# Relative attention: raw scores in pairs of key tiles on two halves of TensorE's rows, a third bank for exact scores, key queries laid by transfers

### What does this kernel compute?

```python
q = split_heads(lin(x, Wq, bq))
k = split_heads(lin(x, Wk, bk))
v = split_heads(lin(x, Wv, bv))
r = jnp.arange(L)
idx = r[None, :] - r[:, None] + (MAX_LEN - 1)
rel = rel_emb[idx]
qk = jnp.einsum('bhld,bhrd->bhlr', q, k) / np.sqrt(HEAD_DIM)
qk = qk + jnp.einsum('bhld,lrd->bhlr', q, rel)
att = jax.nn.softmax(qk, axis=-1)
out = jnp.einsum('bhlr,bhrd->bhld', att, v)
```

### What was edited?

Raw scores: the high halves of four heads' keys (4 x 16 rows) of key tile c stand on rows 0 to 63, those of key tile c + 4 on rows 64 to 127 (`KT2`), and the table of relative rows likewise (`RS2`). A call of `raw` fills both banks of `rel_max_ps`, alternating between the halves. Each half takes 4 matmuls for the keys, 128 columns wide, and 8 for the table, 64 wide. Exact scores have three banks instead of two; the row of maxima and the turned maxima share one bank. Key queries are no longer masked by VectorE: transfers put each head's queries into buffers that were cleared once (`QK`, `QK2`), so a block of queries has 28 transfers instead of 6, and the keys of a batch 14 instead of 6. The order of raw and exact tiles in a step changes to two exact tiles after a pair, and VectorE takes the raw tiles in that order.

```diff
+QL, QB = 2, 3
...
-        pz = s.banks("score_ps", 2)
+        pt = s.banks("turn_ps", 1)
+        pz = s.banks("score_ps", 3)
...
+                for i in range(2):
+                    for hh in range(4):
+                        r = 64 * i + D * hh
+                        engine.dma_start(KT2[r:r + D, b], kd[HI, :, b * S + i * S // 2:b * S + (i + 1) * S // 2].rearrange(
+                            "(g f d) t -> f d g t", f=4, d=D)[hh]).then_inc(key_loaded[b], 16)
...
+                    for r in range(8):
+                        sp.dma_start(Q2[r * D:(r + 1) * D, :, lay_at:lay_at + P], of(HI)).then_inc(q_loaded, 16)
+                        sp.dma_start(QK2[r * D:(r + 1) * D, r % 4::4, at:at + P], of(HI)[:, r % 4::4, :]).then_inc(q_loaded, 16)
                     for r in range(6):
-                        sp.dma_start(Q[r * D:(r + 1) * D, :, at:at + P], qd[QPARTS[r % 3], :, tok:tok + P].rearrange(
-                            "(h d) t -> d h t", d=D)).then_inc(q_loaded, 16)
+                        sp.dma_start(Q[r * D:(r + 1) * D, :, lay_at:lay_at + P], of(QPARTS[r % 3])).then_inc(q_loaded, 16)
+                        sp.dma_start(QK[r * D:(r + 1) * D, r // 3::2, at:at + P], of(QPARTS[r % 3])[:, r // 3::2, :])\
+                            .then_inc(q_loaded, 16)
...
+                def raw(n, c):
+
+                    u, b = n % 2, n // STEPS
+                    at = LB * (n % (QT * QB))
+                    first = RT * n + 2 * c
+                    if c == 0:
+                        pe.wait_ge(raw_laid, n + 1)
+                    if first >= 2:
+                        pe.wait_ge(raw_free, first)
+                    banks = [pm[:, i, :] for i in range(2)]
+                    for g in range(NH // 4):
+                        for i in range(2):
+                            rows = slice(64 * i, 64 * i + 64)
+                            nc.tensor.matmul(banks[i][:, 4 * g * LB:4 * (g + 1) * LB], KT2[rows, b, g, c * P:(c + 1) * P],
+                                             QK2[rows, 4 * g:4 * g + 4, at:at + LB], start=(g == 0), stop=False)
+                    for j in range(0, LB, 4):
+                        x = place(n, c, j)
+                        for i in range(2):
+                            rows = slice(64 * i, 64 * i + 64)
+                            last = nc.tensor.matmul(banks[i].rearrange("p (h l) -> p h l", l=LB)[:, :, j:j + 4],
+                                                    RS2[rows, x:x + P], q4[rows, u, j // 4],
+                                                    start=False, stop=(j == LB - 4))
+                            if j == LB - 4:
+                                last.then_inc(raw_ready, 1)
...
+                def step(t, u):
                     n = QT * t + u
...
+                    out = lambda *tiles: [pv_tile(t, n, rt) for rt in tiles] if u == QT - 1 else None
+                    if n + 1 < N:
+                        raw(n + 1, 2)
+                    score(n, 0)
+                    score(n, 1)
+                    if n + 1 < N:
+                        raw(n + 1, 3)
+                    score(n, 2)
+                    score(n, 3)
+                    out(0)
+                    if n + 1 < N:
+                        turn(n + 1)
+                    score(n, 4)
+                    out(1)
+                    if n + 2 < N:
+                        raw(n + 2, 0)
+                    score(n, 5)
+                    out(2)
+                    if n + 1 < N:
+                        row(n + 1)
+                    score(n, 6)
+                    out(3)
+                    if n + 2 < N:
+                        raw(n + 2, 1)
+                    score(n, 7)
+                    out(4, 5, 6, 7)
...
+                for m in range(QB):
+                    nc.vector.memset(QK2[:, :, m * P:(m + 1) * P], 0.0).then_inc(blank, 1)
+                    nc.vector.memset(QK[:, :, m * P:(m + 1) * P], 0.0).then_inc(blank, 1)
...
                 def step(t, u, before=None):
 
                     n = QT * t + u
...
+                    if n + 1 < N:
+                        take(n + 1, 4, 5)
+                    if n + 2 < N:
+                        lay_raw(n + 2)
+                    if n + 1 < N:
+                        take(n + 1, 6, 7)
+                        peaks(n + 1)
+                    for rt in CAST:
+                        cast(n, u, rt)
+                    if before is not None:
+                        norm(before, 3 * before)
+                    if n + 2 < N:
+                        take(n + 2, 0, 1)
+                        lay(n + 2)
+                        take(n + 2, 2, 3)
```

More of the change, by code:

```diff
@@ L865, with __init__ @@
     WRAP = 512
-    def __init__(self, nc, k, s, rel, RS, half, quarter):
-        self.nc, self.k, self.rel, self.RS, self.half, self.quarter = nc, k, rel, RS, half, quarter
+    def __init__(self, nc, k, s, rel, RS, RS2, half, quarter):
+        self.nc, self.k, self.rel, self.RS, self.RS2, self.half, self.quarter = nc, k, rel, RS, RS2, half, quarter
+        self.groups = s.sb("rel_groups", [P, 8], F32)
         self.ps = s.banks("rel_ps", 2)
@@ L889, in sync @@
                 x = AHEAD * LB + 1 + l
[L890 to L894, removed]
+                sp.dma_start(RS[r:r + D, x:RW], parts[:, hl, 0:2 * S - 1 - l]).then_inc(self.placed, 16)
+        for i in range(2):
+            for l in range(4):
+                r, x = 64 * i + D * l, AHEAD * LB + 4
+                sp.dma_start(self.RS2[r:r + D, x:RW2], parts[:, HI, 3 + i * S // 2 - l:RW2 + i * S // 2 - AHEAD * LB - 1 - l])\
+                    .then_inc(self.placed, 16)
     def wait_placed(self, sp):
-        sp.wait_ge(self.placed, 10 * 16)
+        sp.wait_ge(self.placed, 14 * 16)
     def gpsimd(self, pool):
-        quarter, half, masks = self.quarter, self.half, self.masks
+        half, masks = self.half, self.masks
         pool.memset(self.RS[0:RK], 0.0).then_inc(self.cleared, 1)
         pool.memset(self.RS[RK:RK + 1], 1.0)
-        pool.memset(quarter[:], 1.0).then_inc(masks, 1)
+        pool.memset(half[:], 1.0).then_inc(masks, 1)
         pool.wait_ge(masks, 1)
[L905 to L914, removed]
         pool.affine_select(out=half[:, 0:1], in_=half[:, 0:1], compare_op=ALU.is_ge, fill=0.0,
@@ L987, in relative_attention, with load_keys @@
         CAST = (3,)
+        LOADS = 16 * 28
+        N = NB * QT
         with nc.Block() as block:
-            def load_keys(engine, b, groups):
-                for r in groups:
+            def load_keys(engine, b):
+                for i in range(2):
[3 more added lines that the diff above has]
+                            "(g f d) t -> f d g t", f=4, d=D)[hh]).then_inc(key_loaded[b], 16)
+                for r in range(6):
                     half_of, i = r // 3, r % 3
@@ L1001, in _ @@
                     if m >= 1:
-                        sp.wait_ge(q_loaded, 96 * m)
+                        sp.wait_ge(q_loaded, LOADS * m)
                     if m >= QB:
-                        sp.wait_ge(laid, QT * (m - QB + 1))
-                    at, tok = m % QB * P, m * P
+                        sp.wait_ge(keyed, QT * (m - QB + 1))
+                    else:
+                        sp.wait_ge(blank, 2 * (m + 1))
+                    if m >= QL:
+                        sp.wait_ge(laid, QT * (m - QL + 1))
+                        sp.wait_ge(raw_laid, QT * (m - QL + 1))
@@ L1009, in _ @@
                     if m == 1:
-                        load_keys(sp, 1, range(6))
-                sp.wait_ge(q_loaded, 96 * NB)
-                sp.sem_inc(q_loaded, 96)
+                        load_keys(sp, 1)
+                sp.wait_ge(q_loaded, LOADS * NB)
             @block.tensor
             def _(pe):
[L1016 to L1030, removed]
@@ L1032, in raw, with place @@
-                def raw(t, n, u, rt, b):
+                def place(n, rt, j):
+                    return S + AHEAD * LB - LB * (n % STEPS) + rt * P - j
+                def raw(n, c):
[14 more added lines that the diff above has]
+                        x = place(n, c, j)
+                        for i in range(2):
+                            rows = slice(64 * i, 64 * i + 64)
[4 more added lines that the diff above has]
+                                last.then_inc(raw_ready, 1)
@@ L1033, in raw, with score @@
+                def score(n, rt):
+                    u, b = n % QT, n // STEPS
+                    at = LB * (n % (QT * QB))
                     if rt == 0:
                         pe.wait_ge(laid, n + 1)
[L1035 to L1040, removed]
                         pe.wait_ge(row_ready, n + 2)
@@ L1042, in score @@
                     pe.wait_ge(full_ready, RT * n + rt + 1)
[L1043 to L1047, removed]
+                    bank = pz[:, (RT * n + rt) % 3, :]
+                    for g in range(NH // 2):
+                        last = nc.tensor.matmul(bank[:, 2 * g * LB:2 * (g + 1) * LB], KT[0:RK, b, g, rt * P:(rt + 1) * P],
```

(116 more changed lines are left out.)

78 lines of the change are left out of this document (21 added, 57 removed).

### What did one profiled run look like?

How to read it: one execution, slowest core, us unless ns; L and a number is a source line. 1 busy time by engine, 2 the same in 40 slices (tenths; PEclk the granted TensorE clock), 3 DMA queues, 4 the chain that set the end, 5 groups by cost and what they waited for, 6 DMA issues and landing times. The chain is left out here.

```text
span 2174.2 us, 82513 instructions
## 1 busy us (share of the span) xinstructions
PE 1817.7 (84%) x34824; PEld 1481.0 (68%) x34824; DVE 1515.8 (70%) x2883; ACT 1204.7 (55%) x2137; POOL 1160.2 (53%) x1009
## 2 busy tenths in 40 slices
PE   4998749999999999999722877999999517999998
PEld 3555449999999999999621555777778514666665
DVE  5776648887788888778545886999996684444444
ACT  3223317777677777777524666888885441232222
POOL 1222218888788888878510345777773121444443
PEclk8999859999999999999867988999999856999999
DMA  3000370000000000000110242111110220000001
GB/s 112 0 0 1 108 89 14 16 12 12 12 11 12 19 12 12 4 5 5 46 56 11 52 99 83 43 58 39 58 39 2 80 82 1 1 0 0 0 0 39
DMA packets 95582, 67.56 MB, mean 31 GB/s; under 512 B 63976, under 2 KB 84120, under 8 KB 95304
## 3 DMA queue, kind: packets, MB, share of 16 engines
q1 hardware_dynamic: 94372, 61.72, 10.5%
q10 hardware_dynamic: 932, 1.66, 0.6%
HBM read 47.95 MB, written 14.75 MB: 29 GB/s over the span
## 5 line engine op out<-in xcount | busy, mean ns | idle before, releaser
L1162 POOL TENSOR_TENSOR rel_probs<-rel_prob_full,rel_probs 128x512 f16<-128x512 f32 x512 | 626.6, 1253 | 179.7 <-ACT rel_prob_full L1147 141.4
L1201 DVE TENSOR_TENSOR rel_top<-rel_max_ps,rel_top 128x512 f16<-128x512 f32 x458 | 312.4, 682 | 150.2 <-PE rel_max_ps L1027 150.0
L1144 ACT ACTIVATE rel_probs<-rel_score_ps 128x512 f16<-128x512 f32 x448 | 267.7, 598 | 195.7 <-PE rel_score_ps L1027 189.6
L1147 ACT ACTIVATE rel_prob_full<-rel_score_ps 128x512 f32<-128x512 f32 x512 | 304.0, 594 | 2.0 <-PE rel_score_ps L1027 0.8
L1945 POOL TENSOR_TENSOR heads_probs<-heads_prob_full,heads_probs 128x512 f16<-128x512 f32 (+3 forms) x256 | 248.4, 992 | 104.3 <-DVE heads_probs L1978 63.9
L1027 PE MATMUL rel_score_ps<-rel_step_q_rel,RS 97*128 97x32 f16 x8192 | 286.3, 177 | 0.1
L2281 POOL TENSOR_TENSOR gelu_parts<-gelu_full,gelu_parts 128x512 f16<-128x512 f32 x128 | 148.3, 1159 | 232.2 <-DVE gelu_parts L2297 232.2
L1019 PE MATMUL rel_max_ps<-rel_step_q_key,KT 96*128 96x64 f16 x4192 | 211.3, 194 | 43.6 <-DVE rel_step_q_rel L1188 39.4
L1027 PEld LDWEIGHTS rel_score_ps<-rel_step_q_rel,RS 97*128 97x128 f16 x8192 | 247.4, 96 | 0.3 <-issue 0.2
L1972 DVE TENSOR_TENSOR heads_biased<-heads_ps,heads_toeplitz 128x512 f32<-128x512 f32 (+3 forms) x384 | 197.9, 542 | 42.6 <-PE heads_ps L1864 41.3
L1027 PE MATMUL rel_max_ps<-rel_step_q_rel,RS 96*128 96x64 f16 x4192 | 212.4, 195 | 6.1 <-issue 6.1
(11 more groups left out here) (346 smaller groups left out, 3525.2 us busy)
## 6 DMA issues: line engine op xcount, KB each, us to landing
unit_queries<-causal_QT SPq DMA_DIRECT2D x16, 512.0 KB, 4.0
heads_toeplitz<-bias_tables SPq DMA_DIRECT2D x16, 512.0 KB, 4.1
heads_q<-unit_queries SPq DMA_DIRECT2D x32, 256.0 KB, 4.3
Q<-query_parts SPq DMA_DIRECT2D x96, 64.0 KB, 3.0
ln_out_weight_stage<-in_L_ffn_W SPq DMA_DIRECT2D x4, 1024.0 KB, 11.3
ln_ffn_weight_stage<-in_L_ffn_W SPq DMA_DIRECT2D x4, 1024.0 KB, 11.5
x_rows<-in_x SPq DMA_DIRECT2D x4, 512.0 KB, 5.6
query_parts<-proj_parts SPq DMA_DIRECT2D x2, 1024.0 KB, 5.1
```

The source lines that it names most:

```text
L1144: nc.scalar.activation(probs[:, HI, rt, :, q * LB:(q + 1) * LB], pz[:, rt % 2, :].rearrange("p (h l) -> p h l", l=LB), ACT.Exp)
L1147: nc.scalar.activation(full[:, rt % 4, :], pz[:, rt % 2, :], ACT.Exp).then_inc(full_ready, 1)
L1162: nc.gpsimd.tensor_tensor(probs[:, LO, rt, :, q * LB:(q + 1) * LB], full[:, rt % 4, :].rearrange("p (h l) -> p h l", l=LB), probs[:, HI, r ...
L1201: nc.vector.tensor_tensor(top[:, u % 2, :], pm[:, rt % 2, :], top[:, u % 2, :], ALU.max).then_inc(raw_free, 1)
```

### What were the times without the change?

| what | value |
|---|---|
| time, median of 3 | 2179.79 us |
| profiled execution: its time, its span | 2175.91 us, 2174.2 us |
| granted TensorE clock, mean of the span | 0.926 |
| first raw score of the attention, last one | 295.4 us, 1061.4 us |
| 315 to 1060 us, busy: TensorE, VectorE, ScalarE, GpSimd | 716.9, 591.1, 552.7, 622.9 of 745 us |
| granted clock from 500 to 1060 us | 1.00 |

### What did the forecast say?

TensorE was taken as the bound before the change, GpSimd after it. The sum was 2180 - 59 (loop) + 13 (start) - 2 (shorter prologue), about 2132 us, 8 times in 10 between 2090 and 2174.

### What happened to the run time?

New time over old: 1.0285, so slower.

The changed kernel takes 2242.11 us (median of 4 executions, 2240.03 to 2248.68), the kernel before 2181.1 us beside it: a ratio of 1.0285 (95% interval 1.0273 to 1.0298), about 61 us slower. The profiled execution of the changed kernel was the slowest of its four, 2248.68 us with a span of 2247.0 us, so its trace shows some 7 us more than the median.

A forecast was written before the change was run, and what follows sets the result against it.

The forecast's parts named there:

- The two halves: Raw scores on TensorE: a pair of raw tiles, 0.94 us before, was taken at 0.6 us, giving back 5.4 us a block.
- GpSimd then takes over: Attention loop: GpSimd, 10.0 us a step plus some 3.5 us uneven feeding a block, becomes the bound; 16 blocks give -59 us.
- not last: VectorE in the loop: masking of key queries, 1.04 us a step, goes, but VectorE was said not to be last.
- 44.3 us a block: Attention loop: expected time of a four-step block after the change, 3.7 us less than 48 us.
- The start: Before the first step: 3.3 MB instead of 1.9 MB must land after two clearings, +13 us; shorter prologue, -2 us.
- The counter-case: Attention loop: halves don't overlap, 8 row changes a step cost 0.1 us each; block +2.5 us, about 2230 us; slower 0.16.

### Why was the prediction wrong?

The prediction was 2132 us, faster by 48; the kernel became slower by 61.

**The two halves: right.** The prediction took 0.6 us for a pair of raw tiles, from bounds of 0.90 (one after another) and 0.45 (together). A pair took 0.56 us where two raw tiles had taken 0.94. The exact tile before it takes 0.08 us longer, so 0.64 us is the price of both, and 256 pairs spare TensorE some 77 us of work at the full clock. The halves do overlap: with one half computed after the other a pair took 0.92 us.

**The step that failed: "GpSimd then takes over".** The prediction let all of TensorE's saving shorten the loop until the next busiest engine, GpSimd with 10.0 us a step and some 3.5 us of uneven feeding a block, set the pace, and dismissed VectorE as "not last". That reads busy time only. (Its 44.3 us a block is also 0.8 more than its terms, 40 and 3.5, and no row or run stands behind the 3.5.) It did not ask when a bank comes free. Before, TensorE filled one raw bank while VectorE emptied the other. A pair fills both, so TensorE can't start the next pair before VectorE has taken both tiles into its running maximum (two takes, 1.47 us), and VectorE can't start a take before the pair is done (0.56 us and the handover). With one exact tile of 0.65 us between two pairs, as at the end of a step, TensorE stands idle 1.4 us. Over the attention it waited 89 us for these takes, where two single raw banks had cost it 3.5 us, and GpSimd's own wait for exponentials grew from 141 to 254 us. GpSimd never came to set the pace: it was busy 147 of 200 us where it had been 164 to 169.

**The main cause, shown:** the raw scores have two banks for pairs that need both, so filling and taking alternate instead of overlapping. With four raw banks, one score bank fewer and smaller products with V (no column for the sum) the kernel took 2174.78 us; a control with the same smaller products but two raw banks took 2247.46 us. Those 72.7 us are more than the loss of 61 us. Transfers, order of tiles and pairs are the same in both. The Trainium skill, "TensorEngine Tiling (Array Packing)", section "PSUM Bottleneck", says that tiling speeds up TensorE but not the emptying of its banks. This case agrees: two raw tiles went from 0.94 to 0.56 us, one take by VectorE stayed at 0.69 us (682 ns before, 690 after). Another section of that page of the Trainium skill, "Gotcha 1: PSUM Pressure", says that different row tiles write to different banks; the two banks that one pair here occupies are that.

**A follow-up cost: the clock.** TensorE, idle up to 1.7 us at a time, was granted a mean of 0.87 from 500 to 900 us instead of 1.00; at 1.2 GHz a pair took 0.96 us instead of 0.56. With 20 unused matmuls in the waits the clock rose to 0.97 and 14 us came back (2227.73 us). Part of what the four banks gave back is this clock too, which rose there to about 0.94. So most of the fall went once the waits were filled or removed; while it lasts it makes the turns longer. Its full price is not settled, since the unused matmuls also cost time where the wait was short: between 14 and, as an estimate, 40 us, less than the 72.7 of the banks. Waiting is not all that lowers it: with the halves of a pair computed one after the other it fell to 0.67 with TensorE busy 98% of the time, and why is open.

**The start: nearly right.** 13 us were forecast for the longer first transfers and the clearings, less 2 for a shorter prologue; the first raw score came 14.4 us later. The work on V before it also began 1.4 us later (265.49 instead of 264.09 us), so the transfers and clearings took the 13 and the prologue didn't get shorter.

**What would have been left.** Even with four banks the loop took 758 us (309.7 to 1068.1), 13 us less than the 771 of the kernel before and not 59, and the longer start ate it. So the expected 44.3 us a block was too low as well: 47.4 us were measured (758 / 16). There the turning of the maxima waited 24 us for VectorE's last take, and the clock was at 0.94; how much each of these and the lost score bank holds was not tried. Nor was, for two banks, an order that leaves at least two exact tiles between any two pairs.

**The counter-case.** The prediction's way to the slow side, about 2230 us, came near the time by the wrong road: halves that don't overlap and 0.1 us for each of eight changes between half and full rows. The halves overlap. The price of a change was nearly right: an exact tile's table products take 0.41 us before another exact tile and 0.49 us before a pair, 0.08 us for the change to half rows, once for each of 256 pairs some 20 us. The change back stands inside the pair's 0.56 us, as an estimate 0.09 us (0.33 us for its last matmuls, where as many columns a half took 0.24 on 96 rows). Neither is the loss: the kernel with four raw banks has as many changes and took 2174.78 us.

### What carries over to other kernels?

When a change makes a producer fill several buffers in one go, count buffers in fillings, not in banks: two banks filled together are one buffer, and producer and consumer take turns, however idle both look. Before trusting "the next busiest engine takes over", walk one handover through: when is the buffer free, what may the producer do meanwhile, and is that longer than the consumer's turn. And when work is left out to test a wait, read from the trace how much of it went: with one head of 16 left in VectorE's layouts they went from 1.52 to 0.97 us a step, not to a sixteenth, so the 22 us that came back here (15 in the kernel before) speak of 0.55 us and not of 1.5.

### What did the runs show of the hardware?

- Half the rows alone gain nothing; it is the alternation that gains. The 24 matmuls of a pair took 0.56 us alternating between the halves and 0.92 us one half after the other; two raw tiles on 96 rows had taken 0.94 us. All three at the full clock.
- A TensorE that is busy is not always granted the full clock. In a run that computed each pair's halves one after the other (2395.26 us) TensorE was busy 195.73 of 200 us and was granted 0.67; in the kernel before it was busy 192.15 of 200 us and was granted 1.00. The runs show that the first did its raw scores on half the rows at a time; why the clock fell they don't show.
- GpSimd's subtractions took 1181 ns each instead of the 1254 of the kernel before, with VectorE's layout of key queries gone. That the layout was the reason was not tried.
- A VectorE layout of 96x32 elements took 0.79 us in the mean, the fastest 0.17 us; one of sixteen times as many took 1.11 us in the mean. What held the small ones the runs don't show.
- A change between full and half rows shows in the starts. In the changed kernel's timeline an exact tile's table products take 0.41 us to the next exact tile (737.68 to 738.09) and 0.49 us to a pair (738.60 to 739.09). Back again, with the halves one after the other at the low clock, 8 table products take 0.40 us to the other half (705.68 to 706.08) and 0.56 us to an exact tile (706.48 to 707.04). Half rows are not the only such place: before the matmuls of the row of maxima, which load a single column, the table products also take 0.49 us, in the kernel before too (709.12 to 709.61).

```profile
737.68 0.56 PE L1075 MATMUL rel_score_ps<-rel_step_q_rel,RS 97*128 97x32 f16 x16
738.09 0.68 PE L1068 MATMUL rel_score_ps<-QK,KT 96*128 96x64 f16 x8
738.60 0.56 PE L1075 MATMUL rel_score_ps<-rel_step_q_rel,RS 97*128 97x32 f16 x16
739.09 0.40 PE L1047 MATMUL rel_max_ps<-QK,KT 64*128 64x128 f16 x8
```

The Trainium skill, "TensorEngine Tiling (Array Packing)", section "Key Properties", says that a change of the tiling mode empties TensorE; the 0.08 us agree, and would be its size here.
